# A fused image tower on one Trainium2 core: two stacked rows in place of the picked maxima, and two unread transpositions a slot

## The chip, the core and the metric

The kernel runs on one core of one Trainium2 chip. Its time is that of the device in microseconds, from the start of the program to its end. Each kernel runs several times; the median is compared. One execution is profiled, and the rows shown here come from that one.

## The reference, cut to what matters

Eight images of 3 x 256 x 256 become a gray edge map each (two 3 x 3 filters, absolute values, sum); then come one attention block and one feed-forward block, each behind a layer norm and with a residual. The attention has 16 heads of 16 columns on 256 rows of an image:

```
q = (x @ Wq + bq).reshape(Bb, Nn, H, D)      # k, v alike; H = D = 16, Nn = 256, Bb = 8
q = jnp.einsum('bnhe,ei->bnhi', q, Wp)       # k alike
scores = jnp.einsum('bnhi,bmhi->bnhm', q, k) / math.sqrt(D)
attn = jax.nn.softmax(scores, axis=-1)
out = jnp.einsum('bnhm,bmhe->bnhe', attn, v).reshape(Bb, Nn, E)
```

The feed-forward block multiplies by dequantised weights of 256 x 1024 and 1024 x 256 with a silu between.

## The kernel before, in words

All work is written by hand for each engine (`block.sync`, `block.gpsimd`, `block.vector`, `block.scalar`, `block.tensor`), in one fixed order per engine, with semaphores between them. Precision is kept by splitting each factor into a high and a low part and adding three products. A query and a key of 16 columns therefore become a stack of 48 rows (`SPLIT`): high, low and high against high, high and low. The stacks `qs` and `ks` hold two heads above each other, one at partitions 0 to 47, one at 64 to 111; `store_qk` writes the parts to device memory (`qk_dram`) and `load_qk` reads them back as stacks, by DMAs on SP's queue, twelve for each half of a pair of images.

There are 64 slots (`SLOTS`), one for each pair of heads of an image: eight images, in the code batches, of eight slots. A slot's work passes through these steps:

1. `scores_by_query` (line 1298, TensorE): scores with the queries on the partitions, four matmuls (line 1307), into two of three banks that are used in turn (in the lead-in, of four). It runs `AHEAD` = 10 slots before the slot it belongs to. The first ten units run among the projections of queries, keys and values (`HEAD_AT`), in what the text calls the lead-in.
2. `largest` (line 918, VectorE): two reductions (line 925), the negated maximum over the keys for each query, straight from the bank. The bank is then free; `wait_room` on TensorE waits for that.
3. `split_max` (line 642, GpSimd), once for four slots: the maxima of eight heads are split into high and low parts, in two instructions each (lines 650 and 653). GpSimd's loop over the slots also adds the attention's output to the residual (`add_attention`, line 660) and, in the slots of the list `spare`, makes one step of the feed-forward weights (`w1_step`, `w2_step`) or of the second layer norm (`normalise`).
4. `neg` (line 1360, TensorE): two transpositions (line 1365) bring these maxima into rows; `neg_rows` (ScalarE, line 1144) copies them into the tile `negrow`. `neg_after` says at the end of which slots this is done: the fourth and the eighth of a batch, numbers 3 and 7.
5. `scores_by_key` (line 1312, TensorE): two matmuls with the constant `pick` (line 1330) select a slot's two rows of `negrow` and spread them over all keys, 512 columns each; four matmuls (line 1335) add the scores with the keys on the partitions.
6. `exp_head` (ScalarE, line 1137): an exponential of 128 x 512 for each head, into one of `PBUF` = 11 buffers.
7. `attend` (line 1339, TensorE), after each odd slot: probabilities times values for four heads (line 1355), in four strips of 32 columns of the array; `copy_av` (ScalarE) brings the result out.
8. `out_rows` (line 1368, TensorE): four transpositions, and `scale_out` (VectorE, lines 933 and 936) divides by the sums. `out_after` puts it into slots 3 and 5 of the next batch.

In the last ten slots the first steps of the feed-forward part are mixed in (`N3_AT`, `F1_AT`); behind them comes that part alone. `keep_busy` (line 1259) makes transpositions of the identity that nobody reads; so far it is used at the beginning and once after slot 1.

## Time and profile before

| | before |
|---|---|
| median of 2 runs | 297.52 us (297.39 to 297.64) |
| profiled execution | 295.66 us, its span 293.90 us |
| granted clock of TensorE, mean | 1.00 |
| share of the span: TensorE, its weight loads | 95%, 74% |
| VectorE, ScalarE, GpSimd | 70%, 59%, 49% |

The profiled execution's own time lies 1.86 us below the median of the runs; its span is the time from its first to its last instruction. A share of the span is an average over stages with different limits: the edge maps and projections (to about 90 us), the slots (to about 196 us) and the feed-forward part. TensorE's matmuls overlap, and each shown duration contains the way through the array; what a group of them costs is read from the start of one group to the start of the next.

### The profile page before, as it was taken

To read this page: it belongs to the slowest core of one execution; us is meant where nothing else is said; L and a number is where in the kernel's file an instruction comes from. 1 tells how busy PE (TensorE), PEld (TensorE's weight loads), DVE (VectorE), ACT (ScalarE), POOL (GpSimd) and SP (SyncE) were. 2 spreads that over 40 slices of the span, in tenths; PEclk is the share of its full clock that TensorE was granted. 3 is DMA by queue.
4 is the path that set the end of the run, shared out by engine and by line. 5 is a ranking of instruction groups with operands and counts; after the bars stand their busy time and mean duration, and the time that the engine had idled before them with its cause. 6 is when DMAs were issued, how large, how long until landed. Compare 5 with 4: busy or idle time off the path is not lost.

```text
span 293.9 us, 6337 instructions
## 1 busy us (share of the span) xinstructions
PE 278.9 (95%) x2336; PEld 216.4 (74%) x2336; DVE 205.4 (70%) x394; ACT 173.1 (59%) x330; POOL 144.8 (49%) x286
## 2 busy tenths in 40 slices
PE   5999787999998999999999999999999999999996
PEld 5876657786876666666666665668898998989985
DVE  7668899469988888888898886717926724632323
ACT  2447987855323886777778786786343344434450
POOL 7894389111100028592768655086589399400000
PEclk9999999999999999999999999999999999999999
DMA  6968648997979715676690000000001000200202
GB/s 203 308 184 248 167 176 268 197 268 259 323 206 344 267 30 154 189 214 212 188 169 4 0 2 1 2 3 0 2 0 66 9 0 4 71 0 0 74 0 71
DMA packets 27310, 35.90 MB, mean 122 GB/s; under 512 B 5184, under 2 KB 16272, under 8 KB 27280
## 3 DMA queue, kind: packets, MB, share of 16 engines
q1 hardware_dynamic: 27184, 35.43, 41.1%
q8 instruction: 18, 0.29, 0.5%
q10 hardware_dynamic: 96, 0.07, 0.1%
q14 instruction: 12, 0.10, 0.1%
HBM read 24.42 MB, written 10.49 MB: 119 GB/s over the span
## 4 chain that ended last, share of the span: by engine, by line
PE 70%; DVE 9%; ACT 7%; issue 5%; POOL 3%; DMA 3%; ACTq 1%; SPq 1%; DVEq 0%; POOLq 0%
PE bank L1227 35%; PE bank L1355 9%; PE bank L1307 9%; PE bank L1330 5%; PE bank L1335 4%; DVE negmax L925 4%; PE bank L1373 3%; DMA halo_x<-in_x 2%; PE bank L1365 2%; ACT absd L1104 2%; PE bank L1244 2%; ACT hid L1101 2%; PE bank L1381 1%; ACTq L401 1%; DMA halo<-halo_hl 1%
## 5 line engine op out<-in xcount | busy, mean ns | idle before, releaser
L925 DVE TENSOR_REDUCE negmax<-bank 128x2 f32<-128x512 f32 x128 | 82.1, 684 | 6.9 <-PE bank L1307 6.5
L1137 ACT ACTIVATE probs<-bank 128x512 f32<-128x512 f32 x128 | 66.3, 602 | 30.6 <-PE bank L1335 30.6
L979 DVE TENSOR_TENSOR y_l<-yf,y_h 128x512 fp32r<-128x512 f32 x32 | 24.1, 752 | 38.4 <-ACT yf L1163 38.3
L1160 ACT ACTIVATE y_h<-bank,b1col 128x512 fp32r<-128x512 f32 x32 | 22.0, 689 | 48.0 <-PE bank L1227 47.9
L1227 PE MATMUL bank<-w_h,y_h 128*128 128x256 f32 x128 | 36.9, 288 | 0.4 <-DVE osb L987 0.4
L1227 PE MATMUL bank<-w_l,y_h 128*128 128x256 f32 x128 | 36.2, 283 | 0.0
L1227 PE MATMUL bank<-w_h,y_l 128*128 128x256 f32 x128 | 36.2, 282 | 0.0
L1355 PE MATMUL bank<-probs,vals 128*32 128x256 f32 x512 | 34.3, 385 | 0.0
L1307 PE MATMUL bank<-ks,qs 48*128 48x256 f32 x256 | 32.1, 328 | 1.8 <-DVE negmax L925 0.9
L1307 PEld LDWEIGHTS bank<-ks,qs 48*128 48x128 f32 x256 | 19.3, 184 | 15.9 <-DVE negmax L925 7.6
L1330 PE MATMUL bank<-negrow,pick 48*128 48x512 f32 x128 | 26.1, 404 | 0.6 <-DVE pick L1026 0.6
L650 POOL TENSOR_SCALAR negsplit<-negmax 128x8 fp32r<-128x8 f32 x32 | 5.9, 204 | 41.4 <-DVE negmax L925 37.3
L1335 PEld LDWEIGHTS bank<-qs,ks 48*128 48x128 f32 x256 | 24.2, 184 | 2.7
L1227 PEld LDWEIGHTS bank<-w_h,y_h 128*128 128x128 f32 x128 | 24.4, 191 | 2.2 <-DVE y_l L979 1.2
L1227 PE MATMUL bank<-nt_h,w_h 128*128 128x512 f32 x64 | 25.8, 402 | 0.0
L1335 PE MATMUL bank<-qs,ks 48*128 48x256 f32 x256 | 25.5, 277 | 0.0
L1227 PE MATMUL bank<-nt_h,w_l 128*128 128x512 f32 x64 | 25.3, 395 | 0.0
L1227 PEld LDWEIGHTS bank<-w_h,y_l 128*128 128x128 f32 x128 | 24.4, 191 | 0.7
L1227 PE MATMUL bank<-nt_l,w_h 128*128 128x512 f32 x64 | 24.9, 390 | 0.0
L660 POOL TENSOR_TENSOR hid<-hid,att 128x256 f32<-128x256 f32 x16 | 12.0, 752 | 25.6 <-DVE att L936 25.5
L1227 PEld LDWEIGHTS bank<-w_l,y_h 128*128 128x128 f32 x128 | 24.4, 191 | 0.0
L1163 ACT ACTIVATE yf<-bank,b1col 128x512 f32<-128x512 f32 x32 | 21.8, 682 | 0.0
(164 smaller groups left out, 597.8 us busy)
## 6 DMA issues: line engine op xcount, KB each, us to landing
xr<-in_x SPq DMA_DIRECT2D x8, 768.0 KB, 7.2
qs<-qk_parts SPq DMA_DIRECT2D x48, 128.0 KB, 3.3
ks<-qk_parts SPq DMA_DIRECT2D x48, 128.0 KB, 3.4
qk_parts<-qk_h SPq DMA_DIRECT2D x16, 256.0 KB, 3.1
qk_parts<-qk_l SPq DMA_DIRECT2D x16, 256.0 KB, 3.4
wraw<-in_L_ffn_fc_q SPq DMA_DIRECT2D x4, 512.0 KB, 4.5
wscale<-in_L_ffn_fc_scales SPq DMA_DIRECT2D x4, 512.0 KB, 6.8
out<-osb SPq DMA_DIRECT2D x16, 128.0 KB, 1.8
```

The costliest lines, as they stand in the source:

```text
L660: eng.tensor_tensor(h, h, att[:, u % 2, :], ALU.add).then_inc(s_h2, 1)
L925: eng.tensor_reduce(negmax[:, b % 2, u, v], entry_bank(key)[:, :].rearrange("p (t k) -> p t k", t=NT), AX.X, ALU.max, negate=True).then_in ...
L979: eng.tensor_tensor(y_l[:, p % 2, f], yf[:, n % 2], y_h[:, p % 2, f].bitcast(fp32), ALU.subtract).then_inc(s_y, 1)
L1137: eng.activation(probs[:, n % PBUF], p2[n % 4][:, :], ACT.Exp).then_inc(s_exp, 1)
L1160: eng.activation(y_h[:, p % 2, f], src, ACT.Silu, bias=b1col[:, f:f + 1])
L1163: eng.activation(yf[:, n % 2], src, ACT.Silu, bias=b1col[:, f:f + 1]).then_inc(s_silu, 1)
L1227: ins = eng.matmul(dst, l, r, start=first and i == 0, stop=i == len(steps) - 1 and not more_after)
L1307: ins = eng.matmul(entry_bank(("head", k, v))[:, t * N:(t + 1) * N], qs[rows, r, u, c + t * P:c + (t + 1) * P], ks[rows, r, u, c:c + N], s ...
L1330: eng.matmul(p2[(n + v) % 4][:, :].rearrange("p (t n) -> p t n", t=NT), pick[rows, u % 4:u % 4 + 1].broadcast_to([SPLIT, P]), negrow[rows, ...
L1335: ins = eng.matmul(p2[(n + v) % 4][:, t * N:(t + 1) * N], ks[rows, r, u, c + t * P:c + (t + 1) * P], qs[rows, r, u, c:c + N], start=False, ...
L1355: ins = eng.matmul(av[OROWS * j:OROWS * (j + 1), 0:N], vals[:, b, t, h * VW:h * VW + OROWS], probs[:, (4 * G + j) % PBUF, t * N:(t + 1) * ...
L1373: ins = eng.transpose(entry_bank(key)[:, g * P:(g + 1) * P], otr_of(4 * b + g)[:, t * P:(t + 1) * P], ident[:])
```

## The change: two rows more in the stacks, and where the work moves

The stacks get two rows more: `ks` two rows of ones (`stack_ones`, four DMAs in all), `qs` the high and low part of the negated maxima. So the key scores come out with the maximum already subtracted, in four matmuls of 50 rows, and the picks go. The maxima get into the stacks through device memory: `store_max` writes the copied rows and `load_max` reads them back, both on SP's queue. The low and high parts of queries and keys lie interleaved in device memory now, so that a stack is loaded in eight DMAs.

One exponential covers both heads of a slot (`exp_slot`, 128 x 1024). Query scores run 12 slots ahead; two more units of them are in the lead-in. Maxima are split at slots 0 and 4 of a batch and transposed at 1 and 5, output rows come at 3 and 7. In slots 2 to 51 two unread transpositions stand ahead of the key scores. The division by the sums stays on VectorE. Some buffers change place.

```diff
--- before.py
+++ after.py
-    AHEAD = 10
+    AHEAD = 12
...
-    PBUF = 11
-    OBUF = 6
+    PBUF = 12
+
+    PARTS = 2
+    STACK = SPLIT + PARTS
+    OBUF = 7
+    LOADS = 8
...
-    pick = at("pick", 18.5, [P, 4], fp32r)
-    picked = at("picked", 18.5625, [P, 4], fp32)
...
+    MROWS = HALF + 4 * PARTS
+    neg_dram = nc.dram_tensor("max_parts", [B, 2, MROWS, N], fp32).ap()
+    qk_dram = nc.dram_tensor("qk_parts", [PAIRS, 2, E, 2, COLS], fp32).ap()
...
+        p2 = [ctx.enter_context(nc.psum_tensor(f"slot{r}", [P, 2, COLS], fp32)) for r in range(2)]
+        bank += [p2[r][:, v] for r in range(2) for v in range(2)]
...
-                   ("qkv", 3, 0): 6, ("qkv", 3, 1): 7, ("qkv", 3, 3): 8, ("qkv", 3, 4): 9}
-        NEG_AT = {("qkv", 2, 5): 0}
+                   ("qkv", 3, 0): 6, ("qkv", 3, 1): 7, ("qkv", 3, 2): 8, ("qkv", 3, 3): 9, ("qkv", 3, 4): 10, ("qkv", 3, 5): 11}
+        NEG_AT = {("qkv", 2, 5): 0, ("qkv", 3, 3): 1}
 
         def neg_after(s):
 
             b, i = s // UNITS, s % UNITS
-            if s == 1:
-                return (0, 1)
-            if i in (3, 7) and b + 1 < B:
+            if s >= 0 and i in (1, 5) and b + 1 < B:
                 return (b + 1, i // 4)
 
         def out_after(s):
 
             b, i = s // UNITS - 1, s % UNITS
-            if b >= 0 and i in ((3, 5) if b < B - 1 else (3, 4)):
-                return (b, i // 4 if b == B - 1 else (i - 3) // 2)
+            if b >= 0 and i in ((3, 7) if b < B - 1 else (3, 4)):
+                return (b, i // 4)
...
-                    eng.dma_start(qk_dram[p, op, part, m * P:(m + 1) * P, :], src[:, i, :].bitcast(fp32)).then_inc(s_store[i], 16)
+                    eng.dma_start(qk_dram[p, op, m * P:(m + 1) * P, (1 - part, part)[op], :], src[:, i, :].bitcast(fp32)).then_inc(s_store[i], 16)
...
-                op, slot, v = k // 6, k // 2 % 3, k % 2
-                part = ((0, 1, 0), (0, 0, 1))[op][slot]
+                op, v = k // 4, k % 2
                 dst = (qs, ks)[op]
-                first = HALF * v + slot
-                src = qk_dram[p, op, part, m * P:(m + 1) * P, :].rearrange("(u v d) t -> v d u t", v=2, d=D)[v]
-                eng.dma_start(dst[first:first + SPLIT - 2:3, r, m * 4:(m + 1) * 4, :].bitcast(fp32), src).then_inc(s_load[r][m], 16)
+                rows = qk_dram[p, op, m * P:(m + 1) * P]
+                if k // 2 % 2 == 0:
+                    first, last = HALF * v, HALF * v + 2 * D
+                    src = rows.rearrange("(u v d) a t -> v (d a) u t", v=2, d=D)[v]
+                else:
+                    first, last = HALF * v + 2 * D, HALF * v + 3 * D
+                    src = rows[:, 1 - op].rearrange("(u v d) t -> v d u t", v=2, d=D)[v]
+                eng.dma_start(dst[first:last, r, m * 4:(m + 1) * 4, :].bitcast(fp32), src).then_inc(s_load[r][m], 16)
+
+            def stack_ones(r):
+
+                eng.wait_ge(s_ones[0], 1)
+                for v in range(2):
+                    first = HALF * v + SPLIT
+                    eng.dma_start(ks[first:first + PARTS, r].rearrange("p u (b n) -> p (u b) n", n=N).bitcast(fp32),
+                                  ones[:].unsqueeze(1).broadcast_to([PARTS, 2 * UNITS, N])).then_inc(s_ones[1 + r], 16)
+
+            def store_max(b, half):
+
+                eng.wait_ge(s_neg, 2 * b + half + 1)
+                eng.dma_start(neg_dram[b, half], negrow[0:MROWS, half].bitcast(fp32)).then_inc(s_negst[half], 16)
+
+            def load_max(b, half):
+
+                r, c = (b // 2) % 2, (b % 2) * N
+                eng.wait_ge(s_negst[half], 16 * (b + 1))
+                for v in range(2):
+                    first = HALF * v + SPLIT
+                    src = neg_dram[b, half, HALF * v:HALF * v + 4 * PARTS].rearrange("(a u) n -> a u n", a=PARTS)
+                    eng.dma_start(qs[first:first + PARTS, r, 4 * half:4 * half + 4, c:c + N].bitcast(fp32), src).then_inc(s_maxrow[half], 16)
...
-                for k in range(12):
+                for k in range(LOADS):
                     load_qk(0, m, k)
+            stack_ones(0)
             for i in range(4):
                 store_qk(1, i)
 
...
+            stack_ones(1)
             stored(1, 0)
-            for k in range(12):
+            for k in range(LOADS):
                 load_qk(1, 0, k)
             for i in range(4):
                 store_qk(2, i)
             stored(1, 1)
-            for k in range(12):
+            for k in range(LOADS):
                 load_qk(1, 1, k)
-            for i in range(4):
+            store_max(0, 0)
+            for i in range(2):
                 store_qk(3, i)
+            load_max(0, 0)
+            for i in range(2, 4):
+                store_qk(3, i)
+            store_max(0, 1)
 
             wait_filled(eng, ("qkv", PAIRS - 1, 0))
             for i in range(2):
                 eng.wait_ge(s_store[i], 32 * PAIRS)
-            for part in range(4):
+            for part in range(2):
                 load_ffn(0, part)
+            load_max(0, 1)
+            for part in range(2, 4):
+                load_ffn(0, part)
 
             for s in range(SLOTS):
+                if neg_after(s - 1):
+                    store_max(*neg_after(s - 1))
+                if neg_after(s - 3):
+                    load_max(*neg_after(s - 3))
                 for p in (2, 3):
                     first = UNITS * (2 * p - 3) + 4
                     for m in range(KE):
@@ -520,7 +570,7 @@
                             if k == 0:
                                 stored(p, m)
                             eng.wait_ge(s_p2, max(s, UNITS * (2 * p - 3) + 4 * (m + 1)))
-                            for i in range(3 * k, 3 * k + 3):
+                            for i in range(2 * k, 2 * k + 2):
                                 load_qk(p, m, i)
                 if s in (23, 24):
...
-                if s % UNITS == 1 and b + 1 < B:
-                    split_max(b + 1, 0)
-                if s % UNITS == 5 and b + 1 < B:
-                    split_max(b + 1, 1)
+                if s % UNITS in (0, 4) and b + 1 < B:
+                    split_max(b + 1, s % UNITS // 4)
                 if out_after(s):
                     add_attention(*out_after(s))
...
-            eng.wait_ge(s_ident, 1)
-            link(eng.tensor_reduce(picked[:], ident[:].rearrange("p (v c r u) -> p u v c r", v=2, c=8, r=2)[:, :, :, 0], AX.XY, ALU.add))
-            eng.tensor_copy(pick[:], picked[:]).then_inc(s_pick, 1)
...
-            def exp_head(n):
-                eng.wait_ge(s_p2, n // 2 + 1)
-                if n == 0:
+            def exp_slot(s):
+
+                n = 2 * s
+                eng.wait_ge(s_p2, s + 1)
+                if s == 0:
 
                     eng.wait_ge(s_gray, B)
                 if n >= PBUF:
-                    eng.wait_ge(s_av, (n - PBUF) // 4 + 1)
-                eng.activation(probs[:, n % PBUF], p2[n % 4][:, :], ACT.Exp).then_inc(s_exp, 1)
+                    eng.wait_ge(s_av, (n + 1 - PBUF) // 4 + 1)
+                eng.activation(probs[:, n % PBUF:n % PBUF + 2].rearrange("p v n -> p (v n)"), p2[s % 2][:].rearrange("p v n -> p (v n)"),
+                               ACT.Exp).then_inc(s_exp, 1)
 
                 if b >= 1:
-                    eng.wait_ge(s_p2, UNITS * (b - 1) + 4 * (half + 1))
+                    eng.wait_ge(s_negst[half], 16 * b)
                 eng.activation(negrow[:, half], entry_bank(key)[0:NCOL, 0:N], ACT.Copy).then_inc(s_neg, 1)
...
+            neg_rows(0, 1)
 
             for s in range(SLOTS):
-                exp_head(2 * s)
-                exp_head(2 * s + 1)
+                exp_slot(s)
...
-                    eng.wait_ge(s_load[r][u // 4], 16 * 12 * (b // 4 + 1))
+                    eng.wait_ge(s_load[r][u // 4], 16 * LOADS * (b // 4 + 1))
...
             def scores_by_key(s):
                 b, u = s // UNITS, s % UNITS
-                n = 2 * s
+                if b % 2 == 0 and u == 0 and b < 4:
+                    eng.wait_ge(s_ones[1 + r], 32)
                 if s == 0:
-                    eng.wait_ge(s_pick, 1)
 
                     wait_drained(eng, [key for key in entries[:in_a] if ebank[key] == 3][-1])
                 if u % 4 == 0:
-                    wait_drained(eng, ("neg", b, u // 4))
+                    eng.wait_ge(s_maxrow[u // 4], 32 * (b + 1))
                 if s < 2:
 
                     for q in ((0,), (1, 2))[s]:
                         wait_read(eng, last_turns[q])
-                if n >= 4:
-                    eng.wait_ge(s_exp, n - 2)
-                for v in range(2):
-                    rows = slice(HALF * v, HALF * v + SPLIT)
-                    eng.matmul(p2[(n + v) % 4][:, :].rearrange("p (t n) -> p t n", t=NT), pick[rows, u % 4:u % 4 + 1].broadcast_to([SPLIT, P]),
-                               negrow[rows, u // 4].unsqueeze(1).broadcast_to([SPLIT, NT, N]), start=True, stop=False)
+                if s >= 2:
+                    eng.wait_ge(s_exp, s - 1)
+                if 2 <= s < SLOTS - AHEAD:
+                    keep_busy(2, p2[s % 2][:, 0])
                 for t in range(NT):
                     for v in range(2):
-                        rows = slice(HALF * v, HALF * v + SPLIT)
-                        ins = eng.matmul(p2[(n + v) % 4][:, t * N:(t + 1) * N], ks[rows, r, u, c + t * P:c + (t + 1) * P],
-                                         qs[rows, r, u, c:c + N], start=False, stop=t == NT - 1)
+                        rows = slice(HALF * v, HALF * v + STACK)
+                        ins = eng.matmul(p2[s % 2][:, v, t * N:(t + 1) * N], ks[rows, r, u, c + t * P:c + (t + 1) * P],
+                                         qs[rows, r, u, c:c + N], start=True, stop=True)
                 ins.then_inc(s_p2, 1)
```

## Rows read from the trace of the kernel before

**Rows 1.** The windows: length, busy PE, PEld, DVE, ACT, POOL, clock, DMA share, GB/s.

```profile
66.00:90.00 24.00, 23.55 (x142) 17.76 (x140) 22.93 (x43) 8.83 (x15) 2.74 (x12) 1.00 0.84 259
...
118.00:131.00 13.00, 12.91 (x156) 8.53 (x156) 11.22 (x20) 9.82 (x23) 9.72 (x17) 1.00 0.64 187
...
183.00:198.00 15.00, 14.78 (x150) 9.35 (x152) 6.36 (x16) 11.52 (x23) 6.38 (x15) 1.00 0.01 3
```

**Rows 2.** TensorE's timeline, slots 18 and 19: start, duration, line, operation, shapes, count.

```profile
119.48 0.50 PE L1307 MATMUL bank<-ks,qs 48*128 48x256 f32 x4
119.83 0.39 PE L1330 MATMUL bank<-negrow,pick 48*128 48x512 f32 x2
120.06 0.40 PE L1335 MATMUL bank<-qs,ks 48*128 48x256 f32 x4
120.29 0.39 PE L1330 MATMUL bank<-negrow,pick 48*128 48x512 f32 x2
...
120.84 0.50 PE L1307 MATMUL bank<-ks,qs 48*128 48x256 f32 x4
121.27 1.07 PE L1355 MATMUL bank<-probs,vals 128*32 128x256 f32 x16
122.27 0.43 PE L1365 MATMUL bank<-ident,negsplit 128*112 128x128 f32 x2
```

**Rows 3.** The same timeline after slot 1.

```profile
92.38 0.40 PE L1307 MATMUL bank<-ks,qs 48*128 48x256 f32 x4
92.71 1.09 PE L1262 MATMUL bank<-ident 128*128 128x128 f32 x8
93.64 0.38 PE L1365 MATMUL bank<-ident,negsplit 128*112 128x128 f32 x2
...
94.50 0.40 PE L1330 MATMUL bank<-negrow,pick 48*128 48x512 f32 x2
```

**Rows 4.** The same timeline at output rows.

```profile
125.98 0.44 PE L1373 MATMUL bank<-ident,otr_b 128*128 128x128 f32 x2
126.25 0.38 PE L1373 MATMUL bank<-ident,otr_a 128*128 128x128 f32 x2
126.56 0.50 PE L1307 MATMUL bank<-ks,qs 48*128 48x256 f32 x4
```

**Rows 5.** VectorE's timeline in slots 18 and 19; in brackets idle time before, and releaser.

```profile
120.09 2.57 DVE L925 TENSOR_REDUCE negmax<-bank 128x2 f32<-128x512 f32 x4 [0.24 <-PE bank L1307]
```

**Rows 6.** The timeline of all engines: a split, and output rows in slot 19.

```profile
114.22 0.37 POOL L650 TENSOR_SCALAR negsplit<-negmax 128x8 fp32r<-128x8 f32 x2
...
114.67 0.36 POOL L653 TENSOR_TENSOR negsplit<-negmax,negsplit 128x8 f32<-128x8 f32 x2
...
122.54 0.38 PE L1373 MATMUL bank<-ident,otr_b 128*128 128x128 f32 x2
```

**Rows 7.** GpSimd's timeline behind the same output rows.

```profile
124.04 0.73 POOL L660 TENSOR_TENSOR hid<-hid,att 128x256 f32<-128x256 f32 x1 [2.28 <-DVE att L936]
124.73 1.28 POOL L710 TENSOR_TENSOR w1full<-w1full,wscale 128x512 f32<-128x512 f32 x1
```

**Rows 8.** TensorE's timeline: slot 52's first pick, and what follows slot 63.

```profile
177.00 0.40 PE L1330 MATMUL bank<-negrow,pick 48*128 48x512 f32 x2
...
196.05 0.50 PE L1227 MATMUL bank<-nt_h,w_h 128*128 128x512 f32 x1
```

**Rows 9.** VectorE's timeline at the end of the lead-in.

```profile
86.29 0.75 DVE L915 SCALAR_TENSOR_TENSOR qk_l<-bank,qk_bias,qk_h 128x512 fp32r<-128x512 f32 x1 [0.61 <-ACT qk_h L1128]
...
90.93 0.17 DVE L1025 TENSOR_REDUCE picked<-ident 128x4 f32<-128x16 f32 x1
```

**Rows 10.** Groups of instructions by line: busy us, mean ns, idle time before.

```profile
L1137 ACT ACTIVATE probs<-bank 128x512 f32<-128x512 f32 x128 | 66.3, 602 | 30.6 <-PE bank L1335 30.6
```

**Rows 11.** DMA issues: KB each, median us from issue to landing.

```profile
qs<-qk_parts SPq DMA_DIRECT2D x48, 128.0 KB, 3.3
...
wscale<-in_L_ffn_fc_scales SPq DMA_DIRECT2D x4, 512.0 KB, 6.8
```

More of the change, by code:

```diff
@@ L120, in vit_tower_kernel @@
     masks = at("masks", 141.25, [P, 3, HALF], fp32)
+    ones = at("ones", 142, [PARTS, N], fp32)
     qs = at("qs", 143, [P, 2, UNITS, COLS], fp32r)
@@ L176, in sem @@
             return ctx.enter_context(nc.semaphore(name))
-        bank = [ctx.enter_context(nc.psum_tensor(f"bank{r}", [P, COLS], fp32)) for r in range(8)]
-        p2 = bank[3:7]
-        av = bank[7]
+        bank = [ctx.enter_context(nc.psum_tensor(f"bank{r}", [P, COLS], fp32)) for r in range(3)]
+        p2 = [ctx.enter_context(nc.psum_tensor(f"slot{r}", [P, 2, COLS], fp32)) for r in range(2)]
+        bank += [p2[r][:, v] for r in range(2) for v in range(2)]
+        av = ctx.enter_context(nc.psum_tensor("av", [P, COLS], fp32))
+        bank.append(av)
         s_scharr = sem("scharr_loaded")
@@ L197, in vit_tower_kernel @@
         s_border = sem("gray_borders_zeroed")
-        s_pick = sem("pick_ready")
+        s_ones = [sem("ones_ready"), sem("ones_stacked0"), sem("ones_stacked1")]
+        s_negst = [sem("max_rows_stored0"), sem("max_rows_stored1")]
+        s_maxrow = [sem("max_rows_stacked0"), sem("max_rows_stacked1")]
         s_band = sem("band_ready")
@@ L607, in _ @@
             link(eng.memset(negsplit[:], 0.0))
+            eng.memset(ones[:], 1.0).then_inc(s_ones[0], 1)
             eng.memset(vals[:, :, :, 0:HEADS * VW].rearrange("p b t (h v) -> p (b t) h v", v=VW)[:, :, :, D:VW], 1.0).then_inc(s_zero, 1)
```

13 lines of the change are left out of this document (6 added, 7 removed).

## The prediction

> **What bounds the kernel now.** I read the page first, which says that TensorE is busy almost throughout, and then the split into stretches, which says what stands beside it. In the lead-in (66 to 90 us) VectorE is busy 22.93 of 24 us; in the slot loop (118 to 131 us) TensorE is busy 12.91 of 13 and VectorE 11.22, ScalarE 9.82; in the loop's end (183 to 198 us) TensorE again, and the granted clock is 1.00 throughout, the upper level of 2.4 GHz [rows 1]. The feed-forward part behind the loop is not touched.
>
> The loop itself is read from TensorE's timeline of two slots, start to start [rows 2]: query scores 0.35 us, picks with key scores 0.46, the same 0.55, query scores 0.43, probabilities times values 1.00. That makes 2.79 for a pair of slots without extras. Four key matmuls cost 0.23 (120.06 to 120.29), and so do two picks (119.83 to 120.06).
>
> The decisive number is hidden in this list: four equal score matmuls cost 0.23, 0.35 or 0.43, by what stands beside them. The score matmuls and picks use 48 rows by 128 columns of the array, the value matmuls 128 by 32, transpositions 128 by 128. With a change of shape in front they take 0.35 (119.48 to 119.83); with one behind, 0.33 (92.38 to 92.71 [rows 3]); with both, 0.43 (120.84 to 121.27). A change of shape therefore costs about 0.2 us, half on either side. Transpositions show the same: eight take 0.93 when transpositions follow [rows 3], 0.116 each, but four between two other shapes take 0.58 (125.98 to 126.56 [rows 4]).
>
> **The change part by part.** *Picks and transpositions.* 104 of the 128 picks leave slots 0 to 51 (0.23 a slot) and 24 leave slots 52 to 63. Slots 2 to 51 get two transpositions each, 128 by 128, between score matmuls of 48 (now 50) rows. Two more of them, as four cost 0.58 and one 0.11, cost 0.58 - 0.22 = 0.36, both changes of shape included on their side; the key scores behind them rise from 0.23 to 0.43, or 0.34 where query scores follow. Such a pair of slots is query 0.43, transpositions 0.36, key 0.43, transpositions 0.36, key 0.34, query 0.33, values 1.00: 3.25 us. Bounds for one slot's two transpositions with what they do to their neighbours: 0.22 (2 x 0.11, no change of shape paid) and 0.56 (0.36 + 0.20). I take the upper, as the very step from these query scores to this transposition stands in [rows 3]. The two rows more stay in the same half of the array; I take 0, and bound it by 2/48 of 0.23, 0.01 a slot.
>
> What else stands in a slot: the transposition of the maxima, two instructions, 0.36 by the same count; the output rows, 0.58. From slot 2 to slot 52 there are 25 pairs, 12 of the former and 11 of the latter: 81.25 + 4.3 + 6.4 = 92.0 us with no waiting.
>
> *VectorE's cover.* Its 11.22 us in 13 of today are 2.9 for a pair of slots with all that belongs to it [rows 1], 2.57 of them for four maxima [rows 5], so it is no bound at 3.25. Its latency still shows in one place: after a transposition of the maxima the next query scores need both banks of the last ones. Those start at +1.92 in the pair, VectorE follows 0.5 later (0.61 at 119.48 to 120.09 [rows 2, 5], less the shape's 0.11) and takes 1.28: 3.77 with the release, against 3.61. So 0.16, in the four cases (of 12) that the next paragraph doesn't claim: 0.6.
>
> *Moved: maxima split, output rows.* GpSimd splits the maxima at slots 0 and 4 of a batch now, TensorE transposes them at the end of 1 and 5, and output rows come at 3 and 7. So GpSimd runs in a fixed order: add the attention of slot 3, a step on the feed-forward weights, then the split that slot 5 waits for. From the start of the output rows on TensorE (122.54) the add ends at 124.77, 2.23 later; the weight step takes 1.28, the split 0.81 (114.22 to 115.03) [rows 6, 7]. With a gap of 0.09 and the signal this is 4.47 after the output rows began, where TensorE arrives at 0.58 + 3.25 = 3.83. It waits 0.64. A weight step stands there at slots 11, 15, 19, 23, 31, 35, 39 and 43: eight times, 5.1 us. Bounds: 0 (GpSimd early) and 8 x 1.3 (a step more in front). Queued behind this wait are the next pair's scores, so every engine feels it.
>
> Loop in sum: 92.0 + 0.6 + 5.1 = 97.7, against 177.00 - 94.50 = 82.5 [rows 3, 8]: **+15.2**.
>
> *Lead-in.* Two more units of query scores are made before the loop, where VectorE is full. Its own work there ends at 90.93, where the picks were made [rows 9]. The idle 0.61 before 86.29 is filled, one unit more takes 1.28 and half of the next 0.68: from 90.93 this is 92.3, where slot 0's query scores may go. Then key scores of slots 0 and 1 and the next query scores at 93.65 (a third unit's first maximum), the eight old transpositions and the maxima, 95.4; VectorE frees slot 2's banks at 95.5 (two units of 1.28 from 92.95); 95.6 + 0.43 + 0.36 puts slot 2's key scores at 96.4, not 94.50: **+1.9**. Bounds: 0 and +4 (2.57 for both units, 1.4 for a late transfer).
>
> *Loop's end*, from 177.00 to 196.05 [rows 8]: twelve slots lose 0.23 each, 2.8, and slots 52 and 53 both query scores, 0.9. But slot 53's maxima wait for the split behind slot 51's output rows: 4.47 less their 0.58 is 3.9, where 1.7 of work is left, so 2.2 come back. Output rows move by one pair. **-1.5**. Bounds -4 (no such wait, ScalarE's joined exponential shorter) and 0.
>
> *ScalarE.* An exponential of 512 columns takes 0.60 [rows 10]; one of 1024 lies between that and 1.20, nearer the upper end since the columns are what doubles, and I take 1.0. In the loop it is covered by TensorE (ScalarE is busy 9.82 of 13 us).
>
> *Queues.* Loads per stack fall from 12 to 8; ones (4), stores of the maxima (16) and their loads (32) come on the same SP queue. Loads of a stack land in 3.3 us [rows 11]. From the transposition of the maxima to the key scores that need them there are six slots, over 10 us; a copy, a store and a load of 3.3 each and some wait for ScalarE make about 8. Cost 0; the cover is those 10 us. The feed-forward weights, which now have two of these loads among them, are first needed at slot 10, over 10 us later.
>
> **Sum.** 1.9 + 15.2 - 1.5 = 15.6 us. The profiled execution took 295.66 us (span 293.90), 1.86 below the median of the runs, 297.52: 311.3 on its own count, **313.1** against the median. I say 313.
>
> **A rule against a row.** The first transposition after score matmuls starts 0.33 after their first one instead of 0.23 [rows 3], so its weights did not come in behind them. The Trainium skill (TensorE: Matmul & The Clock Gate, Step-by-step: what each phase is for) says that TensorE pulls a weight load ahead of running matmuls when it goes to the background buffer. By that the two transpositions would cost only their columns, and the sum would be rival 1's. The Trainium skill (TensorEngine Tiling (Array Packing), Key Properties) also says that changing the tiling mode drains TensorE, which leaves the sum as it is. The row sides with the second, so the first weighs little.
>
> **Rivals.** *1. The transpositions cost no more than the picks.* Place: between query and key scores. If the start-to-start times around them stay at 0.11, they cost 0.22 against 0.23 and the loop stands at 82; with 1.9 - 1.5 the time is about 297, and with GpSimd's wait on top 303 (eight times some 0.7, since TensorE arrives earlier at it but loses waits for VectorE that it has today). Not slower by what can be measured, then. It decides if the slot's price is under 0.3. For it: among equal shapes weight loads do run behind, 0.116 for each of eight [rows 3]. Against it, the changes of shape in [rows 2 to 4]. Chance 0.18.
>
> *2. Switches paid, no wait for GpSimd.* If its steps start earlier than I count, only 0.16 is left at each of the 12 places (1.9): 92.0 + 1.9 - 82.5 = 11.4, with 1.9 and -1.5 (or less, as slot 53's wait goes too) 309. Chance 0.20.
>
> *3. The rows of maxima arrive late.* The wait on the copied rows becomes one on transfers: the load for slot 0 is queued behind four stores of query and key parts, those for slots 4 and 28 behind feed-forward weights (6.8 us to land [rows 11]). Up to +1.5 at the start and +3 later: 314 to 319. It decides once the chain exceeds 10 us. Chance 0.09.
>
> *4. The clock falls* in slots 52 to 63, which have fewer matmuls: at the lower level, 1.2 GHz, their TensorE time of 14.78 us in 15 [rows 1] would about double, 325. No stretch here shows it. Chance 0.02.
>
> **How the numbers follow.** My forecast gets 0.48, 313 with 309 to 316 of its own; 0.03 is for what I don't see. The range 302 to 317 takes in the forecast, rival 2, the upper half of rival 1 and most of rival 3; out stay 297 (0.09), some of rival 3 and rival 4. A difference under 2%, 291.6 to 303.5, is about what counts as no change. Slower by more: 0.48 + 0.20 + 0.09 + 0.02, less 0.02 for the forecast's own error: 0.77. Within: rival 1 and that 0.02: 0.20. Faster: 0.03.
>
> **What would show it.** Transpositions: 100 more instructions on the line of the unread ones, about 0.21 from the score matmuls' last pair to the first of them, and 0.2 from the last to the key scores. GpSimd: TensorE's wait before the transposed maxima named after the split, eight times. Lead-in: slot 2's key scores at 96.4; slot 52's at 194. The forecast is wrong if a pair of slots without extras takes 2.8 instead of 3.25, or if the key scores wait on transfers.

## The result, and the profile after

The changed kernel takes 316.29 us (median of 11 runs), the kernel before 297.21 in runs beside them: 1.065 times as long, 95% interval [1.061, 1.070]. A second set gave 316.53 and 1.071 [1.063, 1.079]. Forecast were 313 us and "slower"; the time lies in the range (302 to 317), not in the forecast's own 309 to 316.

The first profile of the changed kernel was of a disturbed execution, so the lines here are from the second set: 315.11 us, span 313.4 (before: 295.66 and 293.90). In three parts, by the starts of TensorE's groups: slot 2's key scores begin at 99.35 (94.73 before, behind the picks at 94.50 [rows 3]), **+4.6**; from there to slot 52's takes 97.21 (82.5), **+14.7**; from slot 52's to slot 63's 17.52 (17.49), **0**. Behind that nothing moved (+0.1). Forecast were +1.9, +15.2 and -1.5.

TensorE's timeline of two slots, a transposition of maxima and an output row in the loop, columns as in [rows 2], in brackets the idle time before and its releaser:

```profile
101.83 0.51 PE L1354 MATMUL bank<-ks,qs 48*128 48x256 f32 x4
102.26 0.44 PE L1309 MATMUL slot<-ident 128*128 128x128 f32 x2
102.63 0.50 PE L1380 MATMUL slot<-qs,ks 50*128 50x256 f32 x4
103.06 0.44 PE L1309 MATMUL slot<-ident 128*128 128x128 f32 x2
103.43 0.50 PE L1380 MATMUL slot<-qs,ks 50*128 50x256 f32 x4
103.77 0.40 PE L1354 MATMUL bank<-ks,qs 48*128 48x256 f32 x4
104.10 1.07 PE L1400 MATMUL av<-probs,vals 128*32 128x256 f32 x16
105.11 0.43 PE L1410 MATMUL bank<-ident,negsplit 128*112 128x128 f32 x2
...
124.00 0.66 PE L1418 MATMUL bank<-ident,otr_a 128*128 128x128 f32 x4
...
128.45 0.40 PE L1410 MATMUL bank<-ident,negsplit 128*112 128x128 f32 x2 [0.53 <-POOL negsplit L704]
```

Read start to start, the pair is query 0.43, transpositions 0.37, key 0.43, transpositions 0.37, key 0.34, query 0.33, values 1.01: 3.28 us, against the 2.79 of [rows 2]. From the start of output rows (124.00) to the transposed maxima (128.45) are 4.45 us; the forecast had 4.47. GpSimd's timeline of that stretch shows why, in the order that was forecast: add, a weight step, and only then the split.

```profile
125.56 0.72 POOL L711 TENSOR_TENSOR hid<-hid,att 128x256 f32<-128x256 f32 x1 [2.94 <-DVE att L985]
126.24 1.29 POOL L771 TENSOR_TENSOR w_l<-w1full,w_h 128x512 fp32r<-128x512 f32 x1
127.49 0.37 POOL L701 TENSOR_SCALAR negsplit<-negmax 128x8 fp32r<-128x8 f32 x2
```

The end of the lead-in on TensorE shows the surprise:

```profile
93.00 0.51 PE L1354 MATMUL bank<-ks,qs 48*128 48x256 f32 x4 [1.16 <-DVE negmax L974]
94.86 0.93 PE L1380 MATMUL slot<-qs,ks 50*128 50x256 f32 x8 [1.36 <-DVE negmax L974]
...
96.16 1.97 PE L1309 MATMUL av<-ident 128*128 128x128 f32 x8
...
99.35 0.50 PE L1380 MATMUL slot<-qs,ks 50*128 50x256 f32 x4
```

And SP's queue ahead of it, its DMA issues:

```profile
80.94 0.40 SPq L464 DMA_DIRECT2D max_parts<-negrow  x1
...
91.80 1.27 SPq L473 DMA_DIRECT2D qs<-max_parts  x2
```

Slot 0's key scores wait from 93.5 to 94.86. The releaser named there, VectorE, had let TensorE go at 93.00 already, so it was another: the rows of maxima, whose store went out at 80.94 behind the stack's loads and whose load could be issued only at 91.80. In the run "same shape" below, the trace names these rows' load itself for the same wait. And the eight transpositions at 96.16 take 1.76 us (to 97.92) where they took 0.93 [rows 3]. The stretches of 2 us say what else happened (columns as in [rows 1]), here and behind slot 52:

```profile
92.00:94.00 2.00, 0.51 (x4) 0.30 (x4) 2.00 (x4) 0.00 (x0) 0.36 (x2) 1.00 0.25 95
94.00:96.00 2.00, 1.14 (x12) 1.10 (x12) 0.82 (x2) 0.60 (x1) 0.36 (x2) 0.81 1.00 377
96.00:98.00 2.00, 2.00 (x12) 1.85 (x10) 1.29 (x2) 1.34 (x2) 0.00 (x0) 0.50 0.86 273
...
198.00:200.00 2.00, 0.30 (x8) 0.00 (x0) 0.00 (x0) 1.32 (x3) 1.83 (x6) 1.00 0.00 0
...
202.00:204.00 2.00, 2.00 (x19) 0.90 (x12) 0.00 (x0) 1.62 (x3) 0.00 (x0) 0.50 0.13 37
```

TensorE is busy for 0.51 and 1.14 of 2 us, and the granted clock goes from 1.00 to 0.50: 1.2 GHz. At 198 the same, after a wait of 2.10 us:

```profile
200.40 0.40 PE L1410 MATMUL bank<-ident,negsplit 128*112 128x128 f32 x2 [2.10 <-POOL negsplit L704]
```

This is slot 53's wait for the split, forecast as 2.2.

### The profile page after: what moved, and what is told of

The parts are those of the page before. It is cut to its first block, busy times and chain, and to the rows that moved or that the text cites. A ratio compares the mean times of both kernels' runs of the same rounds, so it can differ in the third digit from the quotient of the medians.

```text
span 320.2 us, 6182 instructions
## 1 busy us (share of the span) xinstructions
PE 298.0 (93%) x2308; PEld 221.7 (69%) x2308; DVE 205.5 (64%) x392; ACT 172.5 (54%) x266; POOL 146.1 (46%) x287
## 4 chain that ended last, share of the span: by engine, by line
PE 66%; DVE 9%; POOL 8%; issue 6%; ACT 4%; DMA 3%; ACTq 1%; SPq 1%; POOLq 0%; DVEq 0%
PE slot L1274 19%; PE bank L1274 10%; PE av L1400 8%; PE slot L1380 6%; PE bank L1354 5%; PE av L1274 5%; PE slot L1309 4%; PE bank L1418 3%; DVE negmax L974 2%; DMA halo_x<-in_x 2%; PE bank L1410 2%; DVE att L985 1%; ACT hid L1145 1%; ACT absd L1148 1%; ACTq L410 1%
## 5 line engine op out<-in xcount | busy, mean ns | idle before, releaser
L1183 ACT ACTIVATE probs<-slot 128x1024 f32<-128x1024 f32 x64 | 62.5, 1022 | 41.5 <-PE slot L1380 41.5
L1400 PE MATMUL av<-probs,vals 128*32 128x256 f32 x512 | 36.6, 407 | 0.0
L1380 PE MATMUL slot<-qs,ks 50*128 50x256 f32 x256 | 32.8, 343 | 1.5 <-DVE negmax L974 1.5
L1380 PEld LDWEIGHTS slot<-qs,ks 50*128 50x128 f32 x256 | 20.2, 198 | 12.9 <-issue 12.5
L1274 PE MATMUL slot<-w_h,y_h 128*128 128x256 f32 x96 | 27.8, 289 | 0.4 <-DVE osb L1036 0.4
L1274 PE MATMUL slot<-w_l,y_h 128*128 128x256 f32 x96 | 27.1, 283 | 0.0
L1274 PE MATMUL slot<-w_h,y_l 128*128 128x256 f32 x96 | 27.1, 282 | 0.0
L1309 PE MATMUL slot<-ident 128*128 128x128 f32 x100 | 22.9, 312 | 0.0
L1400 PEld LDWEIGHTS av<-probs,vals 128*32 128x32 f32 x512 | 13.8, 113 | 10.9 <-issue 1.9
L1274 PEld LDWEIGHTS slot<-w_h,y_h 128*128 128x128 f32 x96 | 18.3, 190 | 1.9 <-DVE y_l L1028 0.8
L1274 PEld LDWEIGHTS slot<-w_h,y_l 128*128 128x128 f32 x96 | 18.3, 190 | 0.7
```

Source lines behind the costliest of these rows:

```text
L1183: eng.activation(probs[:, n % PBUF:n % PBUF + 2].rearrange("p v n -> p (v n)"), p2[s % 2][:].rearrange("p v n -> p (v n)"), ACT.Exp).then_ ...
L1274: ins = eng.matmul(dst, l, r, start=first and i == 0, stop=i == len(steps) - 1 and not more_after)
L1309: eng.transpose(dst[:, 0:P], ident[:], ident[:])
L1380: ins = eng.matmul(p2[s % 2][:, v, t * N:(t + 1) * N], ks[rows, r, u, c + t * P:c + (t + 1) * P], qs[rows, r, u, c:c + N], start=True, sto ...
L1400: ins = eng.matmul(av[OROWS * j:OROWS * (j + 1), 0:N], vals[:, b, t, h * VW:h * VW + OROWS], probs[:, (4 * G + j) % PBUF, t * N:(t + 1) * ...
```

## The experiments

My theory after the result: three costs of the change stand in a row (changes of array shape around the unread transpositions; GpSimd's split behind a weight step; rows of maxima that come late), and a fourth, the clock, follows wherever TensorE idles. The rivals: that unread work as such costs the time whatever its shape; that TensorE's wait before the maxima has another cause; that the clock falls because there is too little work, not because of single waits.

Executions differ by up to 2.7 us in when the first query scores begin (64.92 to 67.57), so the lead-in below is counted from there to slot 2's key scores (29.48 before). Loop is slot 2 to slot 52, end slot 52 to slot 63, all in us from the profiled execution; the times are medians.

| run | time | ratio | lead-in | loop | end |
|---|---|---|---|---|---|
| before | 295.4 to 296.8 | 1 | 29.48 | 82.50 | 17.49 |
| changed again | 316.53 | 1.071 [1.063, 1.079] | 34.43 | 97.21 | 17.52 |
| same shape | 309.52 | 1.043 [1.037, 1.049] | 33.04 | 89.99 | 20.12 |
| no unread work | 314.85 | 1.059 [1.052, 1.066] | 33.04 | 93.89 | 21.44 |
| early store | 316.24 | 1.064 [1.057, 1.071] | 32.72 | 99.50 | 17.28 |
| steps moved | 310.29 | 1.047 [1.039, 1.055] | 33.37 | 92.84 | 14.75 |
| before, with unread | 319.80 | 1.079 [1.073, 1.085] | 30.02 | 104.12 | 17.49 |
| early store, filled | 316.62 | 1.062 [1.050, 1.073] | 33.76 | 97.60 | 18.67 |
| all four | 301.31 | 1.017 [1.011, 1.023] | 30.85 | 88.12 | 16.58 |
| rows earlier | 305.29 | 1.031 [1.025, 1.037] | 31.89 | 89.88 | 16.58 |
| two unread | 306.14 | 1.031 [1.025, 1.038] | 32.55 | 90.25 | 15.61 |
| none unread | 303.41 | 1.023 [1.017, 1.029] | 30.83 | 91.72 | 14.77 |
| weights later | 296.42 | 1.001 [0.997, 1.004] | 30.88 | 83.16 | 14.75 |

**The changed kernel again.**

> The changed kernel once more, for a second profile. Theory: changes of the array's shape around the unread transpositions and GpSimd's later split make the loop longer: slot 2 to slot 52 takes 97 to 99 us at full granted clock (82.5 before), a pair of slots with output rows 3.85, one with the maxima's transposition 4.2 to 4.3. Rival (clock alone): with a granted clock near 1.00 the loop falls below 92 us. The time is 314 to 318 us in either case.

Its lines are those above; the ratios of the two sets agree.

**The shape, in the changed kernel.**

```diff
-                    keep_busy(2, p2[s % 2][:, 0])
+                    for v in (0, 1, 0, 1):
+                        rows = slice(HALF * v, HALF * v + SPLIT)
+                        eng.matmul(p2[s % 2][:, v, 0:N], ks[rows, r, u, c:c + P], qs[rows, r, u, c:c + N], start=True, stop=True)
```

> The two unread transpositions of a slot become four unread score matmuls of 48 rows, 256 columns: more columns, no change of shape. Theory (shape): q to unread to key all start 0.117 us after one another, so 0.23 a slot instead of 0.56; the query scores of odd slots then wait for VectorE again as before the change, a pair without extras takes 2.8 instead of 3.25, GpSimd's wait grows from 0.6 to about 1.1 in eight places; the loop from slot 2 to 52 takes 88 to 90 us and the time is 306 to 309. Rival (the transpositions cost as work, by their columns): no change, 314 to 318.

309.52 us, just over the expected 306 to 309; the loop fell from 97.21 to 89.99, as expected. TensorE's timeline of two slots (L1378 the unread ones):

```profile
100.34 0.50 PE L1354 MATMUL bank<-ks,qs 48*128 48x256 f32 x4
100.68 0.40 PE L1378 MATMUL slot<-qs,ks 48*128 48x256 f32 x4
100.91 0.40 PE L1382 MATMUL slot<-qs,ks 50*128 50x256 f32 x4
101.15 0.40 PE L1378 MATMUL slot<-qs,ks 48*128 48x256 f32 x4
101.39 0.40 PE L1382 MATMUL slot<-qs,ks 50*128 50x256 f32 x4
```

Unread and key scores take 0.23 to 0.24 each, where transpositions and key scores took 0.37 and 0.43: 0.47 a slot instead of 0.80, with more columns streamed. So the price is not that of the work. That it is the shape, and not the transposition as such, this edit alone can't say; [rows 2] can, where score matmuls take 0.35 us behind value matmuls, which have another shape and are no transpositions. Not all of the gain shows in the loop, since TensorE now comes earlier to the maxima and waits there 0.9 us at a time instead of 0.6 (7.2 us in eight waits, 4.8 in the changed kernel). And the end grew by 2.6 us: behind slot 53's wait, again of 2.10, the clock was at 0.50 for some 10 us.

**The transpositions alone, in the kernel before.**

```diff
+                if 2 <= s < SLOTS - 12:
+                    keep_busy(2, p2[n % 4])
```

> The kernel before with one part of the change alone: two unread transpositions ahead of the picks of slots 2 to 51, all else as it was. My theory (a slot's two transpositions cost 0.56 us between score matmuls, 0.36 for themselves and 0.20 on the neighbours): a pair without extras rises from 2.81 by about 1.1 to 3.9, less what was waiting for VectorE before; the loop from slot 2 to slot 52 from 82.5 by 22 to 28, the time from 296.8 to 319-325. Rival (transpositions cost their columns, 0.22 a slot): pairs about 3.25, the loop +11, the time about 307-308.

319.80 us, as the theory had it: the loop +21.6, a pair without extras 3.73 instead of 2.81. This one part, put into the kernel before, costs more than the whole change did (there the picks went). The rival's 307 to 308 falls. TensorE's timeline of a slot (L1262 the unread ones, L1332 picks, L1337 key scores):

```profile
133.98 0.44 PE L1262 MATMUL bank<-ident 128*128 128x128 f32 x2
134.35 0.50 PE L1332 MATMUL bank<-negrow,pick 48*128 48x512 f32 x2
134.68 0.41 PE L1337 MATMUL bank<-qs,ks 48*128 48x256 f32 x4
135.02 0.44 PE L1262 MATMUL bank<-ident 128*128 128x128 f32 x2
```

The transpositions take 0.37, the picks behind them 0.33 where they take 0.23 in [rows 2], the key scores ahead of the next ones 0.34 instead of 0.23. The Trainium skill (TensorEngine Tiling (Array Packing), Key Properties) says that a change of the tiling mode drains TensorE; the two runs agree, at about 0.2 us a change, half on either side.

**GpSimd's steps moved** out of the slots with output rows.

```diff
-            spare = [s for s in range(10, SLOTS - 8) if s % 8 in (0, 2, 3, 4, 6, 7)]
+            spare = [s for s in range(10, SLOTS - 8) if s % 8 in (0, 1, 2, 4, 5, 6)]
```

> The changed kernel with GpSimd's steps on the feed-forward weights moved from the slots with the output rows (3 and 7 of a batch) to slots 1 and 5, so that no step stands between the add of the output rows and the split of the maxima. My theory (the split comes 0.6 us late behind a step, some eight to ten times): the step from the last value matmul to the first transposition of the maxima falls from 0.91 to about 0.31, pairs with waiting maxima from 4.2-4.33 to 3.71-3.79, the loop from slot 2 to slot 52 from 97.2 to about 92, the time from 316.5 to 311-312. Rival (the wait belongs to the chain add and split alone, or TensorE would wait for VectorE at the same place): pairs stay above 4.1, time 315-317. A third: the steps now delay something else, such as the split in slot 4 behind the step of slot 1, and the wait only moves: time 314-316.

310.29 us; the loop 92.84, the pairs with maxima 3.71 or 3.72, but for one (3.86). TensorE's line at such a place has no idle time ahead of it now:

```profile
113.53 0.43 PE L1410 MATMUL bank<-ident,negsplit 128*112 128x128 f32 x2
```

So the wait was the step's. It also shortened slot 53's wait from 2.10 to 0.87 us; the clock behind it stayed at 1.00, and the end of the loop took 14.75 instead of 17.52.

**No unread work.**

```diff
-                if 2 <= s < SLOTS - AHEAD:
-                    keep_busy(2, p2[s % 2][:, 0])
```

> No unread work in the slots at all. Theory (shape): like the run with score matmuls of the same shape, within 1.5 us, since VectorE's release of the banks then sets the odd slots' query scores; 305 to 308. Rival (work): 0.22 x 50 = 11 us less than the changed kernel and 11 less than with four score matmuls, 304 to 306. Third (clock): without them the granted clock falls below 0.95 in the loop, and the time is above 312.

314.85 us. The expectation of the shape theory (305 to 308) missed, and the third, the clock's (over 312), came out. Stretches of 13 us in the loop:

```profile
118.00:131.00 13.00, 9.84 (x125) 5.84 (x122) 9.55 (x17) 8.68 (x13) 9.04 (x15) 1.00 0.92 186
131.00:144.00 13.00, 11.23 (x102) 7.15 (x106) 8.43 (x16) 6.89 (x10) 6.64 (x10) 0.74 0.70 200
```

TensorE is busy for 9.84 of 13 us, then the clock falls to 0.74 on the mean: what the switches no longer cost is lost there and in two more falls, behind slot 0 and in the loop's end. Whether too little work or the single waits let it fall, this run can't say; "none unread" below bears on it.

**The first rows of maxima earlier**, and the same with twelve more unread transpositions ahead of slot 0's query scores:

```diff
+            store_max(0, 0)
             for k in range(LOADS):
                 load_qk(1, 1, k)
-            store_max(0, 0)
-            for i in range(2):
-                store_qk(3, i)
             load_max(0, 0)
-            for i in range(2, 4):
+            for i in range(4):
                 store_qk(3, i)
...
+            wait_drained(eng, ("head", 10, 1))
+            keep_busy(12, bank[3])
```

> The first rows of maxima are stored before the last stack is loaded, and their load comes right behind it, ahead of four stores of query and key parts. Theory (late rows): slot 0's key scores start 0.3 to 0.5 us behind the query scores of slot 0, not 2.0; with the stall the fall of the clock behind it goes; 2 to 5 us less than the changed kernel, 310 to 314. Rival (VectorE's maxima hold slot 0): its start moves by less than 0.3 us, and the time by less than 0.5.

> The changed kernel with the store of the first rows of maxima ahead of the stack's last loads, its load right behind it, and twelve more unread transpositions on TensorE ahead of slot 0's query scores, into a bank that VectorE has drained. Theory (the clock fell because TensorE stood idle for 1.4 us at 91.6 and again behind slot 1): the granted clock stays at 1.00 in 92 to 100, slot 2's key scores at 96.2-96.8 instead of 99.35, the loop as it was, the time 312.5-314 against 316.5. Rival (the clock falls for another reason there, such as the DMA or the work to come): clock 0.5 again in 94 to 100, slot 2 at 98.5-100, time 316-317.

Both missed their times (316.24 and 316.62), each for a reason that its trace shows. The early store did what it was for: slot 0's key scores 0.34 us behind its query scores instead of 1.86. But 1.36 us of idle time ahead of the latter were left, and the clock fell all the same (TensorE, then a stretch):

```profile
92.97 0.50 PE L1352 MATMUL bank<-ks,qs 48*128 48x256 f32 x4 [1.36 <-DVE negmax L972]
93.31 0.64 PE L1378 MATMUL slot<-qs,ks 50*128 50x256 f32 x8
```

```profile
94.00:104.00 10.00, 9.75 (x55) 6.36 (x56) 4.75 (x9) 4.51 (x6) 1.08 (x6) 0.50 0.75 264
```

With the idle time filled the clock stayed at 1.00 from 84 to 104 us, as expected, although TensorE had stood idle for 1.71 us at 85.68. But in that execution the lead-in had lost time before: ScalarE waited for stores of query and key parts to land (its waits from 76 to 94 us):

```profile
ACT qk_h L1170 <- DMA qk_parts<-qk_l: 5.7, 2, 4.6
```

The changed kernel's second profile has 3.9 us of this too, three others (early store, steps moved, all four) none. One execution of each of the two runs had a mean clock of 0.999 and 1.000, and took 312.50 and 312.00 us; the others, at 0.973 to 0.989, took 316.0 to 317.5. In a profile the filling showed its worth only in the next run.

**All four together**: early store, filling, steps moved, and unread score matmuls in slots 2 to 63 in place of transpositions.

> Everything that the runs so far point to, together: early store and load of the first rows of maxima, twelve unread transpositions ahead of slot 0, GpSimd's steps in slots 1 and 5, and in place of the two unread transpositions four unread score matmuls of 48 rows by 256 columns, in slots 2 to 63. If the three costs are separate (switches of shape, GpSimd's wait, clock): slot 2 at 96.2-96.8, the loop 82-84 (90 of the same-shape run less nine waits of 0.9), slots 52 to 63 17.5-18, the profiled span 294-297 and the time 296-300: within 2% of before. If one of them is no cost of its own, 303 or more.

301.31 us, ratio 1.017, over the expected 296 to 300: slot 2's key scores at 96.61, as expected, the end shorter, but 88.12 us in the loop, not 82 to 84. Most of its batches take 13.50; the pairs from slots 6 and 8 take 5.18 and 5.33 (2.82 and 3.23 in the last run below). TensorE ahead of slot 8's key scores, SP's queue, and the stretch behind:

```profile
107.26 0.79 PE L1376 MATMUL slot<-qs,ks 48*128 48x256 f32 x4 [1.86 <-DMA qs<-max_parts]
```

```profile
97.65 0.88 SPq L488 DMA_DIRECT2D wscale<-in_L_ffn_fc_scales  x2
98.58 0.41 SPq L464 DMA_DIRECT2D max_parts<-negrow  x1
104.44 1.24 SPq L473 DMA_DIRECT2D qs<-max_parts  x2
```

```profile
104.00:117.00 13.00, 11.14 (x116) 7.62 (x118) 7.16 (x13) 6.35 (x10) 2.15 (x6) 0.74 0.07 19
```

The store of slot 8's rows was issued right behind feed-forward weights and had landed by 104.44, 5.9 us later; TensorE idled 1.86 us, and the clock fell. In the changed kernel the loop was slower, and the same delay was covered.

**The second rows earlier**, with four, two and no unread score matmuls a slot.

```diff
             store_max(0, 1)
+            load_max(0, 1)
...
-            for part in range(2):
-                load_ffn(0, part)
-            load_max(0, 1)
-            for part in range(2, 4):
+            for part in range(4):
                 load_ffn(0, part)
```

> The kernel with all four changes, and the load of the second rows of maxima (slots 4 to 7) right behind their store, ahead of the feed-forward weights. Theory (slot 4's key scores waited 1.9 us for these rows, TensorE idled, and the granted clock fell to 0.74 in 104 to 117, which cost the two pairs from slots 6 and 8 about 3.8 us over the others' 3.36-3.40): the clock stays at 1.00 in that stretch, pairs 6 and 8 take 3.2-3.4, the loop from slot 2 to slot 52 falls from 88.1 to 83.5-85, the time from 301.3 to 297-298.5. Rival (the clock falls there whatever the rows do): pairs of 5 us again, 300-302.

> As the run with the second rows earlier, with two unread score matmuls a slot in place of four. If TensorE sets the loop: 0.115 us less in each of 50 slots, 5.7 at most, until VectorE's 2.9 us for a pair of slots decides; loop 79-81, time 293-296, just under the kernel before. If what little TensorE idles lets the clock fall: stretches under 1.00 in the loop and 298-305.

> As the two runs beside it, with no unread work in the slots at all. If the clock fell in the first run without unread work because of TensorE's waits for the split and for late rows, which are gone here, it now holds: loop 76-80, time 290-295, faster than before. If it fell because TensorE has too little to do without unread work: granted clock of 0.5 to 0.9 in several stretches, loop 85-95, time 300-312.

305.29, 306.14 and 303.41 us: all three worse than the run before, because I had read the wait as slot 4's, and it is slot 8's. The edit put all the weights between the two stores; SP's queue in the first of the three:

```profile
99.22 0.91 SPq L488 DMA_DIRECT2D wscale<-in_L_ffn_fc_scales  x2
100.17 0.46 SPq L464 DMA_DIRECT2D max_parts<-negrow  x1
107.26 1.25 SPq L473 DMA_DIRECT2D qs<-max_parts  x2
```

7.1 us to land, and TensorE waited 4.1. The three still answer two questions. Away from that place a batch takes 13.50 us with four, two or no unread score matmuls. They are not free on TensorE (0.23 us for four), but they fill time in which it would wait for VectorE's maxima; with none it waits 0.39 to 0.50 us in most pairs:

```profile
130.88 0.50 PE L1350 MATMUL bank<-ks,qs 48*128 48x256 f32 x4 [0.39 <-DVE negmax L970]
```

And without any, the clock behind the disturbance holds (the run with none):

```profile
104.00:117.00 13.00, 8.02 (x70) 4.82 (x66) 5.25 (x9) 5.23 (x8) 2.15 (x6) 0.58 0.19 68
130.00:143.00 13.00, 11.19 (x138) 6.73 (x134) 11.48 (x20) 9.56 (x13) 9.39 (x16) 1.00 0.87 211
```

So with the waits for the split gone, the loop needs no unread work to keep its clock. The falls of "no unread work" each came right behind a wait (1.37 us at 93.59, 1.00 at 135.46, 2.10 at 197.30); but three more waits of 0.99 to 1.00 us in its loop, and four of 1.00 to 1.01 in that of "same shape", left the clock at 1.00. What else it takes, no run shows.

**The weights later**: "all four", with the last two weight transfers behind the load of slot 8's rows, and unread score matmuls in slots 2 to 51 only.

```diff
             load_max(0, 1)
-            for part in range(2, 4):
-                load_ffn(0, part)
...
                     load_max(*neg_after(s - 3))
+                if s == 4:
+                    for part in range(2, 4):
+                        load_ffn(0, part)
```

> The kernel with all four changes, the last two transfers of feed-forward weights issued after the load of slot 8's rows of maxima rather than ahead of their store, and the four unread score matmuls in slots 2 to 51 only. Theory (in the three runs before, slot 8's rows came 2 to 5 us late because their store was queued behind those weights: issued at 98.58, landed by 104.44 in the first of them; the loop's other batches took 13.50 us whatever the unread work): the store lands in 2 to 4 us, TensorE waits for no rows, the granted clock stays at 1.00 in 104 to 117, pairs 6 and 8 take 3.2-3.4, the loop from slot 2 to 52 84-85, slots 52 to 63 14.8, the profiled span 294.5-297 and the time 295-299, within 1% of before. Rival (the rows are late for another reason, such as SP's turn in its program): slot 8 waits over 1.5 us again, the clock falls behind it, 300-304.

296.42 us against 296.44 of the kernel before: ratio 1.001 [0.997, 1.004]. SP's queue, and the stretch that was slow:

```profile
97.06 0.42 SPq L464 DMA_DIRECT2D max_parts<-negrow  x1
98.89 1.23 SPq L473 DMA_DIRECT2D qs<-max_parts  x2
100.17 1.01 SPq L488 DMA_DIRECT2D wscale<-in_L_ffn_fc_scales  x2
```

```profile
104.00:117.00 13.00, 12.95 (x174) 8.88 (x176) 11.04 (x20) 10.09 (x16) 6.29 (x14) 1.00 0.44 110
```

The same store lands in under 1.9 us once the weights go behind it. The Trainium skill (DMA: Bandwidth & Descriptors, Queues, rings and completion order) says that each DMA engine takes up a ring's descriptors in ring order; 5.9, 7.1 and 1.8 us by what was issued ahead agree. From 60 to 200 us no wait of TensorE is over 0.9 us here, and the granted clock is 1.000 on the mean. With these costs removed, the picks' going brings nothing that can be measured: the loop takes 83.16 us against 82.50, the lead-in 1.4 more, the end 2.7 less. The picks took 0.46 us of TensorE's time in a pair of slots [rows 2]; the run with none unread shows that about as much then goes into waiting for VectorE, for which its query scores waited 0.9 us in the whole execution before.

## Why the prediction was right, and where it was not

**The loop, right to 0.5 us.** 97.21 measured, 97.7 forecast. Its terms: a pair 3.28 (3.25), output rows 0.58 (0.58, 132.05 to 132.63), eight waits for the split, of 0.53 to 0.66 (0.64), in the eight slots named by the steps ahead of them; the pairs with them took 4.27 on the mean (3.25 + 0.36 + 0.64 = 4.25). Undoing the shapes took 7.2 us from the loop and moving the steps 4.4, so both are shown and not only argued; in "weights later" both together took 14.05, the rest being the 2.5 by which the waits had grown without the switches. Rivals 1 and 2 fall. One slip stands in the sum: it has 25 full pairs, but the one from slot 50 has neither query scores nor transpositions of slot 52 in it, and took 3.05 instead of 3.83. Those 0.8 us, less small overruns elsewhere, are the 0.5. Without GpSimd's wait the forecast's terms are 92.0 + 1.9 (rival 2), 93.1 less the slip; with the steps moved the loop was 92.84.

**The lead-in, mis-sized: +4.6, not +1.9.** Two of its steps failed. The first is "cost 0; the cover is those 10 us": from store to load the rows of slot 0 took 10.9 us (80.94 to 91.80) with stack loads ahead of them, and slot 0's key scores came 1.86 instead of 0.34 us behind the query scores. That is the 1.5 that rival 3 had put at the start and that the sum left out. Key scores that wait on transfers were also named as a sign of the forecast being wrong, and the measured 316.3 lies in rival 3's 314 to 319, though of its +3 later nothing came in this kernel. The 3.3 us of [rows 11], on which the chain of "about 8" rests, didn't hold: in the changed kernel the loads of query and key parts land in 4.7 to 6.0 us, and the stores of the low parts, for one, in 8.3 (the median over the execution, before and changed):

```profile
qk_parts<-qk_l SPq DMA_DIRECT2D x16, 256.0 KB, 3.4
qk_parts<-qk_l SPq DMA_DIRECT2D x16, 256.0 KB, 8.3
```

Every profile with the change shows this (5.8 to 8.8 us for these stores from 60 to 92 us, against 3.4 and 3.7 in the two without it). Whether the interleaved layout or the fewer, faster issued loads do it, no run separates. The second is that nothing in the working asked what TensorE's idle time does to its clock: at half of it the eight transpositions alone took 0.8 us more. About 1.1 us came from ScalarE's wait for landing stores, in this execution and not in all (lead-in 34.43, against 33.37 with the steps moved, where it didn't wait). With all three gone, "weights later" has the lead-in 1.4 us longer than before, its unread matmuls of the cheap shape: the two more units of query scores were sized about rightly.

**The loop's end, missed: 0, not -1.5.** The parts that were counted were right: the wait for the split behind slot 51's output rows was 2.10 (2.2). But after it the clock was at 0.50, and the pair from slot 54 took 3.80 instead of the 2.26 that it takes with the steps moved: 1.5 us. Without those, -1.5 would have come out; the term left out is again the clock's.

**Rival 4** had the right place, and the wrong cause and size: the clock fell not for want of matmuls (with none unread the end took 14.77) but behind one wait. In all six profiles in which slot 53 waits 2.10 us for the split it fell there, and in none where this wait is under 0.9. It stayed down for some 3 us in this kernel and for some 14 in "no unread work", whose end took 21.44: against 14.77 that is about 5.5 us for the clock, as 1.2 are the longer wait, and far from a doubling. I gave it 0.02 because no stretch of the trace before showed a fall. That trace has idle times as long, though, in the stage of the edge maps, with the clock at 1.00:

```profile
31.93 0.47 PE L1227 MATMUL bank<-xt_h,wqk_h 128*128 128x512 f32 x1 [1.67 <-DVE xt_l L898]
```

So the length of a wait alone doesn't decide.

The misses add up: +2.7 in the lead-in, -0.5 in the loop, +1.5 at its end and 0.1 behind it make, before rounding, the 3.9 us between the 15.6 forecast and the 19.5 between the spans.

**Open.** Why the clock fell behind some waits and not behind others, and why it stayed down for 3 us or for 14. Why the landing of the stores varies: ScalarE waited for them in executions where those of the low parts took 7.0 to 8.8 us, and not where they took 5.8 to 7.1. Whether the transpositions would cost as much with all else mended wasn't run, nor the layout of the parts or the joined exponential by itself.

## What to carry to other kernels

Price unread work on TensorE by the shapes beside it, not by its columns: four score matmuls of the same shape as their neighbours took 0.23 us a slot, and were hidden where TensorE would have waited for VectorE; two transpositions cost over 0.4 us a slot. Where a small store and its load replace a copy on chip, look at what is queued ahead of them, at the start and behind every weight transfer. And where a change adds a wait of more than a microsecond to TensorE, give what runs after it a second price at half the clock: here, from 90 us on, the clock fell behind every wait of 1.36 us or more, and behind one of the many of about 1.0 in the loop; earlier in the kernel, 1.49 to 2.19 us left it alone.

## What the hardware showed that I had not expected

- The granted clock, 1.00 throughout before, fell to 0.50 on this one core after idle times of TensorE of 1.36, 1.86 and 2.10 us, once of 1.00, and came back some 3 to 14 us later; eight waits of 0.6 us in the loop left it at 1.00, and so did idle times of 1.49 and 1.67 us ahead of projections in the kernel before, and of 2.19 in "weights later".
- With the unread transpositions gone, the kernel was hardly faster (314.85), as the waits that grew let the clock fall.
- One exponential of 1024 columns takes 1023 ns, not twice the 602 of 512 columns [rows 10]. In busy time the gain is smaller: 62.3 us for 64 of them, 66.3 for 128 of the short ones.
